# Layer 0 of a graph network: one picked column in every two steps in place of three in four

**Profile.** The page is one execution under the profiler, slowest core; times in us unless marked ns, Lnnn a source line. Parts: engine busy times, 40 slices in busy tenths (PEclk is TensorE's granted clock), DMA queues, the critical chain, the costliest instruction groups (busy, mean ns, idle before and its releaser), DMA issues.

```text
span 4057.1 us, 52068 instructions
## 1 busy us (share of the span) xinstructions
PE 3582.2 (88%) x18202; PEld 2957.3 (73%) x18202; DVE 2370.0 (58%) x5096; ACT 749.3 (18%) x1666; POOL 2622.3 (65%) x2692
## 2 busy tenths in 40 slices
PE   4799898898998998899998988888898898889998
PEld 3577677776777776777777777777777777778777
DVE  3344444444444444445456777777777777777766
ACT  1222222222222222223331000000000000001111
POOL 6666666666666666666664666666666666666664
PEclk7798899899899899889998999999999999998887
DMA  5122222222222222222221222222222222222221
GB/s 106 33 36 36 35 35 37 35 37 35 35 37 35 35 37 37 34 36 42 37 39 41 50 50 49 48 50 50 50 48 50 50 49 47 48 51 49 53 53 44
DMA packets 408238, 178.34 MB, mean 44 GB/s; under 512 B 279196, under 2 KB 407138, under 8 KB 407874
## 3 DMA queue, kind: packets, MB, share of 16 engines
q1 hardware_dynamic: 319778, 108.26, 11.5%
q0 software_dynamic: 86016, 66.23, 10.4%
q10 hardware_dynamic: 2178, 0.48, 0.1%
HBM read 169.74 MB, written 5.00 MB: 43 GB/s over the span
## 4 chain that ended last, share of the span: by engine, by line
PE 42%; DVE 18%; issue 17%; another core or an unknown queue 14%; POOL 5%; ACT 2%; DMA 1%; DVEq 0%; SPq 0%; POOLq 0%
PE ps_early L879 9%; PE ps_h L879 7%; PE ps_out L786 6%; PE ps_h L837 6%; DVE at_place L1103 5%; POOL edge L561 5%; PE ps_t L879 5%; DVE picked L1112 5%; PE ps_as L778 4%; PE ps_t L804 2%; DVE edgeT L1136 1%; DVE msg L1036 1%; PE ps_nodes L889 1%; DVE acc L1027 1%
## 5 line engine op out<-in xcount | busy, mean ns | idle before, releaser
L561 POOL DMA_INDIRECT edge<-x,resid_sb x1430 | 1417.2, 991 | 724.4 <-issue 383.7
L561 POOL DMA_INDIRECT edge<-x_dram,resid_sb x1258 | 1204.9, 958 | 686.2 <-issue 346.2
L879 PE MATMUL ps_h<-x_parts,at_place 125*128 125x480 f32 x3080 | 791.2, 414 | 22.8 <-issue 17.0
L879 PE MATMUL ps_early<-x_parts,at_place 125*128 125x480 f32 x2680 | 735.6, 422 | 54.9 <-issue 32.8
L1103 DVE TENSOR_TENSOR at_place<-place_row,ps_out 125x1280 fp32r<-125x1280 f32 x440 | 651.0, 1480 | 205.6 <-ACT msg L686 112.8
L879 PE MATMUL ps_t<-x_parts,at_place 125*128 125x480 f32 x3040 | 736.8, 396 | 18.7 <-issue 18.4
L879 PEld LDWEIGHTS ps_h<-x_parts,at_place 125*128 125x128 f32 x3080 | 635.9, 209 | 136.7 <-issue 29.8
L879 PEld LDWEIGHTS ps_early<-x_parts,at_place 125*128 125x128 f32 x2680 | 522.5, 196 | 254.6 <-issue 154.1
L879 PEld LDWEIGHTS ps_t<-x_parts,at_place 125*128 125x128 f32 x3040 | 585.4, 196 | 119.3 <-issue 30.2
L778 PE MATMUL ps_as<-hot,msg 128*97 128x48 f32 x3128 | 365.9, 250 | 223.4 <-issue 93.6
L778 PEld LDWEIGHTS ps_as<-hot,msg 128*97 128x97 f32 x3128 | 347.9, 176 | 263.0 <-issue 102.7
(11 more groups left out here) (77 smaller groups left out, 2123.8 us busy)
## 6 DMA issues: line engine op xcount, KB each, us to landing
edgeT<-e SPq DMA_DIRECT2D x196, 192.0 KB
place_row<-rows_dram SPq DMA_DIRECT2D x440, 62.5 KB
edge<-e SPq DMA_DIRECT2D x196, 128.0 KB
edge<-x,resid_sb POOLq DMA_INDIRECT x1430
edge<-x_dram,resid_sb POOLq DMA_INDIRECT x1258
x_win<-xT SPq DMA_DIRECT2D x391, 9.0 KB
acc<-xT SPq DMA_DIRECT2D x10, 234.4 KB
feats<-x SPq DMA_DIRECT2D x10, 234.4 KB
```

Source lines behind the costliest of these rows:

```text
L561: pool.indirect_dma_start(out=cols, out_offset=None, in_=rows_of, in_offset=bass.IndirectOffsetOnAxis(ap=index, axis=0)).then_inc(done, 16)
L879: last = nc.tensor.matmul(banks[q % len(banks)], lhsT=at_place[:, q % PLACED, c, :], rhs=x1_parts[:, c, part, :], start=(c == 0 and part = ...
```

**Starting point.**

| what | before |
|---|---|
| time, median of 3 runs | 4057.02 us (4055.85 to 4059.57) |
| the profiled execution's time, its span | 4058.95 us, 4057.1 us |
| TensorE busy, share of the span | 3582.2 us, 88% |
| VectorE busy | 2370.0 us, 58% |
| ScalarE busy | 749.3 us, 18% |
| GpSimd busy | 2622.3 us, 65% |
| TensorE granted clock, 60 to 180 us | 0.71 |
| TensorE granted clock, 500 to 1000 us | 0.91 |
| picked matmuls of layer 0 | 2680 records, 735.6 us busy |

**Task.**

```python
tmp = jnp.concatenate([x[dst], x[src], edge_attr], axis=1)   # 48 + 48 + 32 columns
h = jax.nn.relu(tmp @ W1 + b1)                               # 128 hidden
msg = h @ W2 + b2
out = jax.ops.segment_sum(msg, dst, num_segments=N_NODES)
x = _layernorm(x + out, axis=-1)
...
m = jax.nn.relu(x[src] + edge_attr_48)                       # layer 1
x = _layernorm(x + (1.0 + eps[0]) * x + segment_sum(m, dst), axis=-1)
```

**Patch.** The plan of layer 0 walks in strides of four steps from step 14 and makes a pick for each pair (begin, end) in the list. Before, a stride had picks over its first step, over its second, and over its third and fourth together: ten, ten, five and five chunks, 134 picks in the layer. After, it has one over its first two steps and one over its last two: five chunks in each step, 89 picks. Every other group has its fourth tile gathered. Layer 1 has a plan of its own, which stays.

```diff
     picks, units = [], {}
     for s in range(first, last, 4):
-        for begin, end in ((s, s), (s + 1, s + 1), (s + 2, s + 3)):
+        for begin, end in ((s, s + 1), (s + 2, s + 3)):
             if end >= last:
                 continue
             q, each = len(picks), CHUNKS // (end - begin + 1)
             for step in range(begin, end + 1):
                 units[step] = [(q, (step - begin) * each + c) for c in range(each)]
             picks.append((2 * (end + 2) + 1, begin - 1, end + 1))
```

**Forecast.** Layer 0, with GpSimd's gathers and TensorE's matmuls in lockstep, was taken to set the change: 57 us of gathers, or near it 53 us from longer steps, over the kernel before, giving 4,110 us, between 3,960 and 4,160.

**Effect.** New time over old: 1.0121, so slower.

The changed kernel takes 4104.58 us (median of 6 runs, 4101.14 to 4114.05) against 4056.44 us for the kernel before (6 runs, 4052.71 to 4060.73): 1.0121 times as long, 95% interval 1.0108 to 1.0134, or about 48 us more.

The account below looks back on a forecast made before the run.

Parts of the forecast that it names:

- The 57 us of GpSimd's work: Layer 0, steps 14 to 192: 45 more gathers at 1.26 us, 0.315 us a step, about 57 us in all.
- The 247 us of matmul time that the change removes: TensorE in layer 0: 900 matmuls fewer at 0.275 us, about 247 us, 1.4 us a step; whether it pays left open.
- The low clock as the price: TensorE in layer 0, with less to do, waits for gathers and falls to the low clock more often, gaps repaid at half speed.
- The line through the stretch without picks: Layer 0 steps: 11.65 us at no pick, 10.77 at 0.75, so 11.07 at 0.5; 0.3 us more, 53 us over 179 steps.
- The other side: Layer 0: TensorE sets the pace, GpSimd's waits go, a step becomes 9.45 us, ending about 3,820 us; chance of faster 0.30.
- The prediction's 1.66 us of waits a step: Layer 0, middle stretch: the part of GpSimd's 10.77 us step beyond its own work, taken as waiting for other engines.

**Why the prediction was right.**

The main cause: the change gives GpSimd 45 gathers more in layer 0 (a gather is the DMA that fetches the rows of a tile of 128 edges, a step the work on two groups of four such tiles). Under the kernel's hold-backs, the semaphores that keep a gather waiting for a given point of TensorE's step, every gather lengthens the layer by about its own duration. Adding just these 45 gathers to the kernel before, its matmuls untouched, took 4113.23 us against 4057.85 us, 55 us more; leaving them out of the changed kernel took 4042.54 us, under the kernel before.

**The 57 us of GpSimd's work** was reckoned as 45 gathers of 1.26 us. Measured: 55 us when they are added to the kernel before (47 to 66 us by the interval), 1.23 us each. On the other side, the changed kernel stands at 1.0121 of before and the same without the 45 gathers at 0.9968, so they cost 1.5% of 4,057 us, 62 us. This term was right in size and in place.

**The 247 us of matmul time that the change removes** was left open: it would pay, or TensorE would idle. It pays little. With the gathers of before and the matmuls of the change the kernel is 0.32% faster (0.21 to 0.44%), 13 us. The prediction gave this no term. The 55 us for the gathers less the 13 us for the matmuls, each measured by a run of its own, make 42 us, and 48 us were measured, within the intervals. (The 62 us less 13 us give 48 us by construction, for both are taken against the same run.)

**The low clock as the price** is the step that failed. The prediction said that an idle gap is paid back at half speed and that TensorE would therefore fall to the low clock more often, and took this for the way to longer steps. TensorE does fall: 0.83 of full clock from 500 to 1000 us, against 0.91. The payback is there too: of the 1.4 us a step that the removed matmuls were reckoned at, TensorE's busy time fell by 0.23 us only, from 9.75 to 9.52 us. But it costs nothing here that can be seen. Within the changed kernel's trace, stretches of 50 us at a clock of 0.77 hold 34 to 36 gathers and those at 0.88 to 0.93 hold 34 or 35. At a mean clock of 0.874, with the gathers of before, the kernel was faster than before. With zero-weight matmuls that bring the clock back to 0.902 the changed kernel took 4114.65 us (ratio 1.0145, 1.0120 to 1.0170), no better than without them (1.0121, 1.0108 to 1.0134). What is lost at 1.2 GHz is, as these runs suggest, time that TensorE would have spent waiting. The Trainium skill, "TensorE: Matmul & The Clock Gate", section "HAM oscillation — how this bites in real kernels", describes a kernel in which waits for data bring the clock down so that the next batch of work starts slow, and counts the slow time as a loss. The first half agrees with the trace here, the clock of 0.83; the second does not carry over, since the gathers set the step.

**The line through the stretch without picks**, the steps early in layer 0 in which all eight tiles are gathered and none is picked by matmuls (11.65 us a step at no pick, 10.77 us at three in four steps, so 11.07 us at one in two) met the measured 1,400 us / 127 steps = 11.02 us, but for another reason than the clock, and that much was luck. The steps differ in their gathers, 8, 7.25 and 7.5. A gather's own time is 0.99 us busy and 0.30 us ahead of it, and in all six traces with hold-backs GpSimd waits a further 1.4 us a step. The sum of 1.4 us and 1.29 us for each gather is 11.7, 10.8 and 11.1 us for the three, within 0.1 us of what was measured, although the clock was 0.71, 0.91 and 0.83. A line in picks is a line in gathers.

**The other side**, that GpSimd's waits would go with the lighter steps and a step fall to 9.45 us, did not happen. The prediction's 1.66 us of waits a step holds some of the 0.30 us that stand before every gather; without them the waits are 1.44 us a step before the change and 1.39 us after. A lighter TensorE does not give them back. Nor did it free them to take all hold-backs out: GpSimd then waited for buffers instead, and both kernels came out slower than the kernel before with hold-backs, the changed one at 1.0329 of its time. The semaphores in the traces show where the waits stand: in the changed kernel the waits of over 0.4 us, from 500 to 1900 us, add up to 172 us beyond the 0.30 us, and 149 us of them are at gathers held back until TensorE's output layer has got to their point; in the kernel before it is 113 of 182 us. To take out this one hold-back alone was not tried, and why its release comes so late is not settled.

**What to carry to other kernels.**

When a change trades one engine's work for another's, reckon both sides apart and look for the quantity that stays constant while the load shifts: here GpSimd's waits, 1.39 to 1.46 us a step in every variant with hold-backs, so that one more gather costs about its own 1.29 us. A clock that falls need not be a loss: in this kernel the steps of one trace were as long at a low clock as at a high one. Matmuls that add nothing test this too, but they bring work along with the clock. To split a trade, add the one side to the old kernel and take it out of the new one; the two runs bound the price from both ends.

**What the runs showed of the hardware that was not expected.**

- TensorE's load hardly moved layer 0. Taking out 900 matmuls, 247 us at the mean time of one before the change, gave 13 us; 890 zero-weight matmuls put back gained nothing (4114.65 us with them, 4104.58 us without).
- Letting GpSimd issue its gathers as soon as a buffer is free, in place of at fixed points of TensorE's step, made the kernel before 3.9% slower, and the gathers rarer: 880 in 1,400 us in place of 941, and 903 in place of 952 in the changed kernel, which came out 3.3% over the kernel before with hold-backs.
- ScalarE's copies of the messages can start long after the recorded end of the output matmuls that they read. In the changed kernel's timeline, by the program's order, the copies at 985.05 us read the output of the matmuls at 972.93 us; ScalarE had then been idle for 12.18 us with no releaser shown, and GpSimd resumed 0.28 us after it:

```profile
972.93 1.96 PE L786 MATMUL ps_out<-w_sb,hT 128*128 128x48 f32 x16
...
985.05 0.55 ACT L686 ACTIVATE msg<-ps_out 128x192 fp32r<-128x192 f32 x2 [12.18 <-remote]
985.33 0.94 POOL L561 DMA_INDIRECT edge<-x,resid_sb  x1 [2.02 <-remote]
```

  The copies wait for the semaphore of TensorE's output layer; this gather carries a wait for that of the hidden layer, whose matmuls are recorded at 974.73 to 976.68 us. Both come free at nearly one time, some 8 us or more after the records. What holds them back was not tried.
